# AdaLN transformer block on one core: the last batch's attention in two phases by query tiles, FFN of 384 tokens beside the second phase, and a new start of batch 0

## Chip, cores and metric

The kernel runs on one core of one Trainium2 chip. The metric is the device time in microseconds (us) of one execution. Each comparison is made between medians of executions on the same chip.

## What is computed

`x` is (4, 512, 128) in float32: 4 batches of 512 tokens of 128 features. Cut to what matters:

```python
mod = (silu(c) @ wmod).reshape(4, 6, 1, 128)
sa, ca, ga, sb, cb, gb = mod[:, 0], ..., mod[:, 5]      # ga, gb: magnitude floored at 0.25
h = layernorm(x) * (1 + ca) + sa
Q, K, V = (heads(h @ W) for W in (WQ, WK, WV))          # 16 heads of 8
score = Q @ K.T / sqrt(8) + causal_mask
x = x + ga * (softmax(score) @ V) @ WO
h = layernorm(x) * (1 + cb) + sb
c = broadcast(in_c)                                     # state, per token
for t in range(4):                                      # scan over the BATCH axis
    f = sigmoid(h[t] @ wf.T + c @ uf.T + bf)
    i = sigmoid(h[t] @ wi.T + c @ ui.T + bi)
    g = tanh(h[t] @ wc.T + c @ uc.T + bc)
    c = f * c + i * g
y = tanh(h @ wo.T + c @ uo.T + bo)                      # final c, for all 4 batches
return x + gb * y
```

The attention is causal, so a query of token tile i (128 tokens) needs keys of tiles 0 to i alone. The scan of the FFN runs over the batches, token by token: the final state of a token needs that token of all 4 batches, and the output of every batch needs the final state. Nothing of the output of any batch can therefore be made before the last batch's attention is done for those tokens.

## The kernel before

All of it is one program with five engine streams, each in an order written out by hand (`PE_ORDER`, `ACT_ORDER`, `DVE_ORDER`, `POOL_ORDER`; `max*3` means three times the step `max`, and a step's number is its count so far). An engine runs its steps strictly in that order and waits at semaphores.

Attention works in units of 4 heads (16 units, 4 for each batch). A unit has 10 banks of scores of 512 columns. Each bank is computed twice. First for the row maximum: `max` on PE (L742, bf16, 64 rows of Q and K that hold the high, middle and low parts of the floats) into one of 3 PSUM banks `ps_max`, then the masked minimum of the negated scores on DVE (L558). POOL splits a unit's maxima in three bf16 parts (`max_parts`, L349 to L352), PE transposes them (`maxT`, L812), ACT copies them to `mrow` (L455) and a DMA writes them into rows of `Qst` (L458), so that the second score product comes with the maximum already subtracted. Then `exp`: PE (L755) into one of 2 banks `ps_exp`, and ACT's exponential into `Pr` (L390). POOL zeroes the part of `Pr` above the diagonal (`mask`, L360), and `pv` on PE (L774, float32, four heads beside each other in strips of 32 columns of the array) multiplies with V and accumulates in `ps_out`. A step `pv` is one key tile of 4 heads.

Per batch come beside it: `stat1`, `rstd1`, `apply1` (layernorm on DVE and POOL), `lnT1` (4 transposes on PE, L719), `q`, `k` (L803), `v` (L808), the split of q and k in parts (ACT, DVE, POOL) and 24 DMAs that stack the parts in `Qst` and `Kst` (`load_slots`, L252); and behind it `out_copy`, `outT` (L817), `norm` (division by the sum of the exponentials), `attnT` (L822), `wo` (L828, the sum with x on DVE at L633), `stat2`, `rstd2`, `apply2`, `lnT2`, the gates `gate_f`, `gate_i`, `gate_c` (L834 the part with the state, L838 the part with h; tanh on ACT at L376) and on DVE `forget` (L527) and `state` (L532, L535). All of these steps take turns on two shared PSUM banks in the order of PE's list: a step waits until the step two places before it was drained.

The last batch is finished behind the lists, in two halves of 256 tokens (`HALVES`): `out_copy`, `outT`, `norm`, `attnT`, `wo`, layernorm and gates (L849, L888), then 8 pieces (2 halves by 4 batches) of the output: L855 and L905 (h and state with the output weights) into 8 different PSUM banks (`ps_piece`), tanh (L504), times gb (L690), transpose (L910), sum (L696), DMA (L288). By then all attention is over and all banks are free.

PE starts with 14 transposes of a constant matrix (`keep_running`, L725) and makes 7 more ahead of `lnT1` of batch 0; their results are not read.

Of the kernel before, what the change touches and what calls it, by code (L numbers as in the profile page):

```python
# [5 lines left out]
BF16 = mybir.dt.bfloat16  # L6
# [10 lines left out]
G = B * GB  # L17
# [19 lines left out]
CLEARS = 4  # L37

# [14 lines left out]
mod lnT1 q k lnT1 mod2 q max*4 v max*2 k max*7 maxT max*4 v max exp*2 max*3 exp*2 max exp*2 max maxT exp max*4 exp*2 max*2  # L53
exp*2 max*2 exp max exp*2 pv exp maxT exp max*2 pv max exp ga max*2 exp pv max exp lnT1 exp max exp pv max exp max exp max
exp pv max exp max maxT exp q exp max exp pv*2 max exp pv max exp max exp*2 max*2 k exp*2 max pv exp max exp max maxT pv max
outT pv max exp*2 max pv exp*2 max exp max*2 exp lnT1 exp max*2 exp pv max exp*2 max pv exp max*2 maxT pv*2 max*2 exp k max*2
exp max exp*2 max exp max outT exp*2 max pv max exp*2 max maxT pv exp max exp max pv max pv exp max exp max*2 v max exp*2
max*2 exp max exp pv maxT max exp*2 max pv exp max*2 q max exp*2 max pv exp pv max exp*2 max*3 exp*2 maxT c0 max exp pv max
exp attnT exp max pv exp max exp max pv*2 exp max exp max*2 exp max exp max exp outT maxT max exp*2 max pv exp max exp max*2
pv exp max*2 exp pv max exp max pv exp max wo max exp max exp pv exp max exp max maxT pv max exp pv*2 max exp max exp outT  # L60
exp max*2 exp maxT exp max exp max exp max pv exp max exp max pv exp max*2 exp pv exp max exp max pv exp max exp max maxT v
exp*2 max pv exp max exp pv outT exp max*2 exp pv exp max exp pv exp max exp attnT max exp max exp pv exp max exp max maxT wo
exp max*2 exp pv lnT2 max exp*2 max pv*2 exp max exp gate_f exp max exp pv max exp*2 max maxT gate_i exp max pv*2 max exp max
# [876 lines left out]
```

## Time and profile before

| what | value |
|---|---|
| median of 3 runs | 212.09 us (211.28 to 215.63) |
| profiled execution, its own time | 212.5 us |
| its span, first to last instruction | 210.8 us |
| mean granted TensorE clock | 0.960 |
| PE busy | 186.4 us (88%) |
| VectorE (DVE) busy | 166.8 us (79%) |
| ScalarE (ACT) busy | 130.5 us (62%) |
| GpSimd (POOL) busy | 87.1 us (41%) |

The busy times are sums over the whole span. PE's busy time takes in the modelled drain of each matmul, so PE that is shown as busy need not be streaming all of that time. The profiled execution's own time is 1.7 us above its span, which is what lies around the instructions, and 0.4 us above the median of the runs.

### The profile page before, as it was taken

The page shows a single profiled execution, that of the slowest core. Times are in us where ns is not written, and L with a number is a line of the kernel's source. Part 1 is how long each engine was busy: PE and PEld are TensorE (multiplying, and loading weights), DVE is VectorE, ACT ScalarE, POOL GpSimd, SP SyncE. Part 2 cuts the span into 40 slices and gives each one's busy share as a digit, 9 for nine tenths or more (in the row PEclk, how much of TensorE's full clock was granted, in tenths as well). Part 3 has the DMA queues.
Part 4 walks back from the last instruction along what each step waited for, and adds up shares of the span by engine and source line. Part 5 has one row for each costly group of instructions (what it writes and reads, how often), then busy time and mean ns, then how long its engine had stood idle before and what let it go on. Part 6 is the DMA issues. An engine that isn't in the chain of part 4 may idle for free.

```text
span 210.8 us, 4255 instructions
## 1 busy us (share of the span) xinstructions
PE 186.4 (88%) x1343; PEld 84.5 (40%) x1344; DVE 166.8 (79%) x681; ACT 130.5 (62%) x259; POOL 87.1 (41%) x209
## 2 busy tenths in 40 slices
PE   6675786878999989999999999999999999969893
PEld 5524231521233333343343433434334434337771
DVE  2515669799699999999999999999999844145274
ACT  5033420376487797866979677888888669321551
POOL 8450125345343874446546423646353383202100
PEclk9999997665899999999999999999999999999999
DMA  5204361333000002320002321000000000000005
GB/s 150 74 9 145 108 191 48 102 101 105 2 6 2 0 24 93 103 84 21 2 5 71 105 93 50 5 2 6 2 2 3 2 2 3 0 0 2 0 28 174
DMA packets 13759, 10.15 MB, mean 48 GB/s; under 512 B 2972, under 2 KB 13468, under 8 KB 13724
## 3 DMA queue, kind: packets, MB, share of 16 engines
q1 hardware_dynamic: 11992, 8.89, 13.2%
q10 hardware_dynamic: 1744, 0.99, 1.6%
q8 instruction: 11, 0.18, 0.4%
q14 instruction: 12, 0.10, 0.2%
HBM read 2.23 MB, written 1.05 MB: 16 GB/s over the span
## 4 chain that ended last, share of the span: by engine, by line
PE 56%; DVE 24%; ACT 10%; issue 4%; DMA 2%; ACTq 2%; POOL 1%; POOLq 0%; DVEq 0%
DVE ps_max L558 15%; PE ps_out L774 13%; PE ps_exp L755 10%; PE ps_max L742 7%; ACT Pr L390 6%; PE ps_shared L803 5%; PE ps_shared L838 3%; PE ps_shared L834 3%; DMA wmod_sb<-in_wmod 2%; DVE negm L558 2%; PE ps_shared L808 2%; PE ps_shared L719 2%; DVE z_sb L609 2%; PE ps_shared L828 1%; PE ps_max L888 1%
## 5 line engine op out<-in xcount | busy, mean ns | idle before, releaser
L558 DVE CUSTOM_DVE_ANT_0 ps_max<-ps_max,mask 128x512 f32<-128x512 f32 (+3 forms) x256 | 116.2, 525 | 5.5 <-PE ps_max L742 5.4
L390 ACT ACTIVATE Pr<-ps_exp 128x512 f32<-128x512 f32 x160 | 88.9, 601 | 28.4 <-PE ps_exp L755 24.9
L360 POOL TENSOR_SCALAR_AFFINE_SELECT Pr<-Pr 128x256 f32<-128x256 f32 (+1 forms) x96 | 44.9, 500 | 50.3 <-ACT Pr L390 50.2
L742 PE MATMUL ps_max<-Kst,Qst 64*128 64x512 bf16 (+3 forms) x256 | 57.4, 324 | 5.2 <-DVE negm L558 4.8
L755 PE MATMUL ps_exp<-Qst,Kst 64*128 64x128 bf16 (+3 forms) x256 | 55.4, 312 | 3.1 <-ACT Pr L390 2.3
L774 PE MATMUL ps_out<-Pr,Vst 128*18 128x128 f32 (+3 forms) x512 | 45.5, 444 | 0.5 <-issue 0.5
L558 DVE DVE_READ_ACCUMULATOR2_ANT negm<- 128x1 f32 x256 | 35.9, 140 | 0.0
L742 PEld LDWEIGHTS ps_max<-Kst,Qst 64*128 64x128 bf16 x256 | 17.5, 97 | 34.4 <-DVE negm L558 20.6
L755 PEld LDWEIGHTS ps_exp<-Qst,Kst 64*128 64x128 bf16 x256 | 16.6, 95 | 36.1 <-ACT Pr L390 25.3
L774 PEld LDWEIGHTS ps_out<-Pr,Vst 128*18 128x18 f32 x512 | 9.8, 96 | 15.4 <-issue 13.2
L803 PE MATMUL ps_shared<-hT,w_qkv 128*128 128x512 f32 x16 | 12.4, 879 | 0.9 <-issue 0.9
L336 POOL TENSOR_TENSOR parts_sb<-rem,parts_sb 128x512 bf16<-128x512 f32 x6 | 6.9, 1157 | 13.3 <-ACT parts_sb L406 13.3
L349 POOL CAST mparts<-negm 128x16 bf16<-128x16 f32 x16 | 3.5, 219 | 21.2 <-DVE negm L558 21.1
L445 ACT ACTIVATE parts_sb<-ps_shared 128x512 bf16<-128x512 f32 x8 | 4.8, 604 | 10.4 <-PE ps_shared L803 10.4
L527 DVE SCALAR_TENSOR_TENSOR fc<-gates,state 128x512 f32<-128x512 f32 x4 | 3.0, 748 | 9.8 <-ACT gates L376 9.8
L617 DVE TENSOR_TENSOR rem<-ps_shared,parts_sb 128x512 f32<-128x512 f32 x8 | 5.5, 689 | 6.1 <-ACT parts_sb L445 6.1
L609 DVE TENSOR_SCALAR z_sb<-x_sb,meanvar,rstd 128x128 f32<-128x128 f32 x28 | 9.7, 410 | 0.0
L838 PE MATMUL ps_shared<-h2T,ffn_wT 128*128 128x512 f32 x18 | 9.5, 610 | 0.0
L597 DVE BATCH_NORM_STATS2 stats<-x_sb 128x6 f32<-128x128 f32 x28 | 6.1, 279 | 3.6 <-DMA x_sb<-in_x 3.5
L719 PE MATMUL ps_shared<-ident,z_sb 128*128 128x128 f32 x28 | 5.4, 324 | 3.1 <-DVE z_sb L609 3.1
L440 ACT ACTIVATE hT<-ps_shared,mod 128x512 f32<-128x512 f32 x4 | 3.1, 778 | 7.8 <-PE ps_shared L719 7.8
L532 DVE SCALAR_TENSOR_TENSOR ig<-gates 128x512 f32<-128x512 f32 (+1 forms) x5 | 2.9, 583 | 6.4 <-ACT gates L376 6.4
(140 smaller groups left out, 212.3 us busy)
## 6 DMA issues: line engine op xcount, KB each, us to landing
Qst<-parts_sb SPq DMA_DIRECT2D x47, 64.0 KB, 2.1
Kst<-parts_sb SPq DMA_DIRECT2D x45, 64.0 KB, 2.1
out<-Pr SPq DMA_DIRECT2D x8, 128.0 KB, 1.8
x_sb<-in_x SPq DMA_DIRECT2D x3, 256.0 KB, 4.1
ffn_wT<-in_ffn SPq DMA_DIRECT2D x1, 512.0 KB, 3.9
wmod_sb<-in_wmod ACTq DMA_DIRECT2D x1, 384.0 KB, 5.2
Qst<-mrow ACTq DMA_DIRECT2D x16, 12.0 KB
w_qkv<-in_wqkv SPq DMA_DIRECT2D x1, 192.0 KB, 2.7
```

Source lines behind the costliest of these rows:

```text
L336: nc.gpsimd.tensor_tensor(out=parts[:, n % 2, op, 2], in0=rem[:, op], in1=parts[:, n % 2, op, 1], op=ALU.subtract).then_inc(parts_lo[op], 1)
L360: last = nc.gpsimd.affine_select(out=blocks, in_=blocks, compare_op=ALU.is_ge, fill=0.0, base=0, pattern=[[0, blocks.shape[1]], [1, P]], c ...
L390: nc.scalar.activation(Pr[:, g % 2, k], ps_exp[n % 2][:], ACT.Exp, scale=SCALE).then_inc(exp_drained, 1)
L558: last = nc.vector.tensor_tensor_reduce(out=pb[:, c0:c0 + w], in0=pb[:, c0:c0 + w], in1=mask[:, S - w:S], scale=-1.0, scalar=-MASKED, op0= ...
L609: nc.vector.tensor_scalar(z_sb[:, m % 2, i], src[:, n, i], meanvar[:, m % 2, i, 0:1], rstd[:, m % 2, 1, i:i + 1], ALU.subtract, ALU.mult). ...
L719: last = nc.tensor.transpose(pb[:, P * i:P * (i + 1)], z_sb[:, m % 2, i], ident[:])
L742: last = nc.tensor.matmul(pb[:, c0:c0 + w], Qst[head_rows(h), b % 2, (h0 + h) // 2, P * i:P * (i + 1)], Kst[head_rows(h), b % 2, (h0 + h) ...
L755: last = nc.tensor.matmul(ps_exp[n % 2][:, c0:c0 + w], Kst[head_rows(h), b % 2, (h0 + h) // 2, P * j:P * (j + 1)], Qst[head_rows(h), b % 2 ...
L774: last = nc.tensor.matmul(ps_out[CW * x:CW * x + 2 * VW, P * j:S], v, Pr[:, g % 2, bk, c0:c0 + S - P * j], start=gg == 0 and j == 0, stop= ...
L803: fills(nc.tensor.matmul(pb[:], w_qkv[:, "qk".index(kind)], hT[:, n % 2], start=True, stop=True))
L834: nc.tensor.matmul(pb[:], ffn_wT[:, 4 + i], state2[:], start=True, stop=False)
L838: fills(nc.tensor.matmul(pb[:], ffn_wT[:, i], h2T[:, n], start=n == 0, stop=True))
```

## The change

**Two phases.** Batch 3 becomes two steps: "A" has the queries of tiles 0 to 2 (384 tokens), "B" the queries of tile 3. There are now 20 units (`UNITS`): 12 of 10 banks as before, 4 of 6 banks (phase A), 4 of 4 banks (phase B). The banks stay 160, all of 512 columns, with new strips: in phase B a bank holds one head's query tile 3 against key tiles 0 to 3. Its `max` is one matmul of 512 columns, its `exp` is 4 matmuls of 128 columns. `pv` goes from 64 steps to 76, `maxT` and `max_parts` from 16 to 20, `mask` from 32 to 36; a unit of phase A writes its maxima by two DMAs.

**FFN in the lists.** The tail behind the lists is gone. `outT` to `state` of 384 tokens of batch 3 stand in the lists beside phase B, and so do two more pairs of gates. The output is now 6 pieces (`PIECES`): four of 384 tokens (one per batch), two of tile 3 for two batches each. They go through the same two shared banks (`gates`, `h`, `y`). gb is applied by DVE (`hg`) for the first four pieces, and by a matmul with a diagonal `gb_diag` for the last two.

**Start.** POOL makes the first two `rstd1` before `consts` and the clearing of V; DVE does `apply1` of batch 0 before `mod`; ACT does `silu` before it fills `Kst` and issues the small DMA of c ahead of half of x; PE does `mod2` and `v` of batch 0 before the first `max`, and `lnT1`, `q` of batch 1 behind the first banks. The transposes that only keep PE busy become 19 at the start, 4 before `lnT1`, 7 before `q` and 45 before the first `max`; and behind each of the first 12 `max` banks stands one more matmul of 512 columns into `ps_exp`, which nothing reads.

All four lists are new. Their last lines, and the first of PE:

```diff
 PE_ORDER = order("""
-mod lnT1 q k lnT1 mod2 q max*4 v max*2 k max*7 maxT max*4 v max exp*2 max*3 exp*2 max exp*2 max maxT exp max*4 exp*2 max*2
...
-exp outT lnT2 max exp*2 max pv gate_c exp max attnT max exp*2 pv exp*2 pv*2 exp*2 wo maxT pv exp*2 gate_f gate_i exp*2 gate_c
-exp*2 pv exp*2 outT lnT2 exp*2 pv*3 exp*2 gate_i gate_f pv*4 gate_c
+mod lnT1 q k mod2 v max*3 lnT1 max*4 q max*7 maxT max*2 k max*3 exp max*2 exp max exp*3 max exp maxT max exp max*2 exp max v
...
+max exp max exp pv*2 max exp max exp wo maxT pv max exp max exp gate_i gate_c exp*2 pv exp lnT2 pv*2 exp max exp maxT gate_f
+outT exp*2 pv*3 max exp*2 maxT gate_i exp max exp gate_c outT exp*2 maxT pv*8 attnT lnT2 exp*2 wo gate_c gate_f exp gate_i
+exp*2 pv lnT2 pv*2 exp*2 gate_f gate_i gate_c pv*5 outT*2 h attnT wo h y h lnT2 gates y h*2 y*2 h y*2
...
 DVE_ORDER = order("""
...
-max apply1 max*17 k max*22 q max*3 norm max*25 wo max*15 norm max*3 stat2 max*3 apply2 max*6 wo max*4 stat2 max*2 apply2
-max*4 norm max*3 forget max state wo stat2 forget apply2 state norm forget state
...
+max*2 q max*8 apply1 max*12 k max*19 q max*10 norm max*22 wo max*4 stat2 max*5 norm max*3 apply2 max*13 wo stat2 max*2 norm
+max*5 wo max apply2 max forget state max stat2 max apply2 max*2 norm forget state wo stat2 apply2 forget state forget state
+norm*2 wo hg stat2 y hg apply2 y forget hg state hg y*4
...
+WARM = {"first": 19, "lnT1": 4, "q": 7, "max": 45}
+WARM_BANKS = 12
...
+TILES = {"F": range(0, 4), "A": range(0, 3), "B": range(3, 4)}
+STEPS = ((0, "F"), (1, "F"), (2, "F"), (3, "A"), (3, "B"))
+UNITS = [(b, g, ph) for b, ph in STEPS for g in range(GB)]
+STRIPS = {
...
+    "A": (((0, 0, 0, 384), (0, 2, 384, 128)), ((1, 0, 0, 384), (1, 2, 384, 128)), ((0, 1, 0, 256), (2, 1, 256, 256)),
+          ((3, 0, 0, 384), (3, 2, 384, 128)), ((2, 0, 0, 384), (2, 2, 384, 128)), ((1, 1, 0, 256), (3, 1, 256, 256))),
+    "B": tuple(tuple((h, j, P * j, P) for j in range(NT)) for h in range(HG)),
+}
+PIECES = [((t,), TILES["A"]) for t in range(B)] + [((0, 1), TILES["B"]), ((2, 3), TILES["B"])]
...
-            keep_running(14)
+            keep_running(WARM["first"])
             for kind, n in PE_ORDER:
-                if (kind, n) == ("lnT1", 0):
-                    keep_running(7)
+                if n == 0 and kind in WARM:
+                    keep_running(WARM[kind])
                 if kind == "max":
...
                     last.then_inc(max_filled, 1)
+                    if n < WARM_BANKS:
+                        nc.tensor.matmul(ps_exp[h % 2][:], Qst[head_rows(h), b % 2, at, 0:P], Kst[head_rows(h), b % 2, at], start=True, stop=True)
                     continue
...
+                elif kind == "gates":
+
+                    b, ph = STEPS[LAST]
+                    cols = span(TILES[ph])
+                    pe.wait_ge(state_ready, BEFORE[LAST] + 2)
+                    for i in range(3):
+                        nc.tensor.matmul(pb[:, P * i:P * (i + 1)], ffn_wT[:, 4 + i], state2[:, cols], start=i == 0, stop=False,
+                                         skip_group_check=True)
+                    wait_drained(pe, "lnT2", LAST)
...
+                elif kind == "h":
+
+                    batches, tiles = PIECES[n]
+                    cols, step = span(tiles), (END_A if n < B else LAST)
+                    w = P * len(tiles)
+                    wait_drained(pe, "lnT2", step)
+                    for at, t in enumerate(batches):
+                        nc.tensor.matmul(pb[:, w * at:w * (at + 1)], ffn_wT[:, 3], h2T[:, t, cols], start=at == 0, stop=False,
+                                         skip_group_check=True)
+                    pe.wait_ge(state_ready, step + 2)
...
```

## Rows read from the trace of the kernel before

**Rows 1.** The page, busy tenths of PE and DVE in 40 slices and PE's clock

```profile
PE   6675786878999989999999999999999999969893
...
DVE  2515669799699999999999999999999844145274
...
PEclk9999997665899999999999999999999999999999
```

**Rows 2.** Windows: stretch: length, busy us (count) of each engine, clock, DMA, GB/s

```profile
24.30:56.00 31.70, 25.68 (x116) 9.64 (x118) 26.59 (x119) 12.81 (x27) 13.49 (x30) 0.73 0.32 98
...
33.90:40.30 6.40, 5.47 (x22) 2.77 (x24) 5.32 (x21) 0.90 (x2) 4.36 (x8) 0.50 0.16 54
...
44.50:54.20 9.70, 8.50 (x42) 2.16 (x40) 7.99 (x40) 5.53 (x11) 4.20 (x12) 0.50 0.25 84
...
56.00:164.00 108.00, 104.35 (x937) 41.31 (x941) 107.40 (x459) 87.28 (x178) 52.43 (x133) 1.00 0.10 33
164.00:186.40 22.40, 22.29 (x152) 9.21 (x144) 9.53 (x25) 13.25 (x25) 9.24 (x18) 1.00 0.01 2
186.40:208.10 21.70, 18.07 (x93) 14.07 (x92) 13.62 (x45) 8.73 (x19) 1.99 (x4) 1.00 0.10 30
```

**Rows 3.** Timeline from 163 to 168 us: start, us, engine, line, operation [idle before]

```profile
164.38 0.69 DVE L532 SCALAR_TENSOR_TENSOR ig<-gates 128x512 f32<-128x512 f32 x1
...
166.50 0.69 DVE L633 TENSOR_TENSOR x_sb<-ps_shared,x_sb 128x512 f32<-128x512 f32 x1 [0.71 <-PE ps_shared L828]
...
166.72 0.41 PE L774 MATMUL ps_out<-Pr,Vst 128*18 128x128 f32 x8
...
167.06 0.39 PE L755 MATMUL ps_exp<-Qst,Kst 64*128 64x384 bf16 x4
...
167.22 0.87 DVE L597 BATCH_NORM_STATS2 stats<-x_sb 128x6 f32<-128x128 f32 x4
```

**Rows 4.** Timeline of PE alone, 170 to 184 us

```profile
171.02 0.39 PE L755 MATMUL ps_exp<-Qst,Kst 64*128 64x512 bf16 x2
171.34 1.12 PE L834 MATMUL ps_shared<-state,ffn_wT 128*128 128x512 f32 x2
...
175.14 0.66 PE L817 MATMUL ps_shared<-ident,oT 128*128 128x128 f32 x4
...
178.12 0.59 PE L755 MATMUL ps_exp<-Qst,Kst 64*128 64x384 bf16 x4
178.64 1.12 PE L834 MATMUL ps_shared<-state,ffn_wT 128*128 128x512 f32 x2
...
180.46 1.02 PE L834 MATMUL ps_shared<-state,ffn_wT 128*128 128x512 f32 x2
```

**Rows 5.** The chain that ended last: start us, us, what

```profile
72.85 1.38 DVE z_sb L609 x4
...
135.37 0.95 PE ps_shared L808 x8
```

**Rows 6.** Timeline of the end, columns as in 3

```profile
187.16 0.65 ACT L486 ACTIVATE oT<-ps_out 128x256 f32<-128x256 f32 x2
...
207.02 1.08 DVE L696 TENSOR_TENSOR Pr<-ps_max,x_sb 128x256 f32<-128x256 f32 x3
```

**Rows 7.** Waits of DVE, 22 to 56 us: total us, times, longest

```profile
DVE ps_max L558 <- PE ps_max L742: 5.0, 4, 1.8
```

**Rows 8.** Timeline of the start, columns as in 3

```profile
1.60 3.25 PE L725 MATMUL ps_exp<-ident 128*128 128x128 f32 x14 [1.60 <-POOL ident L304]
...
4.44 0.38 DVE L600 BATCH_NORM_AGGREGATE meanvar<-stats 128x2 f32<-128x6 f32 x4
...
11.53 3.75 PE L803 MATMUL ps_shared<-hT,w_qkv 128*128 128x512 f32 x4 [0.92 <-issue]
...
22.96 1.03 PE L742 MATMUL ps_max<-Kst,Qst 64*128 64x512 bf16 x4
...
25.64 2.07 PE L808 MATMUL ps_shared<-w_qkv,hT 128*128 128x128 f32 x8
```

More of the change, by code:

```diff
@@ L84 @@
+halve_u rstd1 mask max_parts mask lo_q mask max_parts lo_k mask max_parts mask*2 max_parts lo_k mask*2 max_parts mask*2
+max_parts mask lo_q mask max_parts mask*2 max_parts mask max_parts mask*2 rstd2 mask max_parts mask max_parts mask max_parts
+mask*3 rstd2 max_parts*2 mask*2 max_parts mask*2 rstd2 max_parts mask*2 rstd2 mask*2 rstd2
 """, {"lo_q": 1, "lo_k": 1})
-SHARED = ("mod", "mod2", "c0", "ga", "lnT1", "q", "k", "v", "maxT", "outT", "attnT", "wo", "lnT2",
-          "gate_f", "gate_i", "gate_c")
@@ L102, in exp_bank @@
-def exp_bank(k):
-    return bank_strips(k)
-def max_bank(k):
-    return [(h, NT - 1 - j, c0, w) for h, j, c0, w in bank_strips(k)]
-def strip(h, j):
-    return next((k, c0) for k in range(NBANK) for hh, jj, c0, _ in exp_bank(k) if (hh, jj) == (h, j))
+SHARED = ("mod", "mod2", "c0", "ga", "lnT1", "q", "k", "v", "maxT", "outT", "attnT", "wo", "lnT2", "gate_f", "gate_i", "gate_c",
+          "gates", "h", "y")
+SHARED_AT = {w: n for n, w in enumerate([w for w in PE_ORDER if w[0] in SHARED])}
+TILES = {"F": range(0, 4), "A": range(0, 3), "B": range(3, 4)}
@@ new lines @@
+MASKS_TO = [sum(v < u for v, _ in MASKS) for u in range(NU + 1)]
+ROWS_TO = [sum(2 if ph == "A" else 1 for v, (_, _, ph) in enumerate(UNITS[:u + 1]) if v % 2 == u % 2) for u in range(NU)]
+PVS = [(u, j) for u, (_, _, ph) in enumerate(UNITS) for j in range(TILES[ph][-1] + 1)]
+BEFORE = [max([-1] + [e for e in range(s) if STEPS[e][0] == b - 1 and set(TILES[STEPS[e][1]]) & set(TILES[ph])])
+          for s, (b, ph) in enumerate(STEPS)]
+END_A = STEPS.index((B - 1, "A"))
+PIECES = [((t,), TILES["A"]) for t in range(B)] + [((0, 1), TILES["B"]), ((2, 3), TILES["B"])]
@@ new lines, with span, tile_slice, queries @@
+NORMS = [(kind[-1], n) for kind, n in DVE_ORDER if kind in ("stat1", "stat2")]
+NORM_TILES = [list(range(NT)) if which == "1" else list(TILES[STEPS[n][1]]) for which, n in NORMS]
+Z_TO = [sum(len(t) for t in NORM_TILES[:m]) for m in range(len(NORMS) + 1)]
+def span(tiles):
+    return slice(P * tiles[0], P * (tiles[-1] + 1))
+def tile_slice(tiles):
+    return slice(tiles[0], tiles[-1] + 1)
+def queries(ph, j):
+    return slice(P * max(j, TILES[ph][0]), P * (TILES[ph][-1] + 1))
+def max_bank(ph, k):
+    if ph == "B":
+        return [(k, NT - 1, 0, S)]
+    return [(h, TILES[ph][-1] - j, c0, w) for h, j, c0, w in STRIPS[ph][k]]
@@ L501, in _ @@
[L501 to L504 removed]
+                        tanh_gate(gates[:, i, cols], src[:, cols], i).then_inc(done, 1)
         @block.vector
```

556 lines of the change are left out of this document (259 added, 297 removed), and 3 rows, old and new, of the table STRIPS.

## Prediction

> **What bounds the kernel now.** I read the page's tenths first, then windows, then the order of time at the seams. The tenths show three stages [rows 1]: a start up to about 56 us in which neither PE nor DVE is full and PE's clock drops; a long middle with both at nine tenths; and from 164 us a stretch in which DVE falls to four tenths. The windows give them sizes [rows 2]. From 56 to 164 us DVE is busy for 107.4 of 108.0 us: its 124 banks of maxima and the layernorms set the pace, and PE, with 104.4 us shown, is close behind. From 164 to 186.4 us PE is busy for 22.3 of 22.4 us and DVE for 9.5: no maxima are left, but 18 `exp`, 12 `pv` and six gates are. From 186.4 us on nothing is full: a chain of small steps of batch 3 on all engines, 18.1 us of PE in 21.7. The last maximum ends at 164.4 us, where `ig` starts [rows 3], so 46.4 us of the span lie behind it. The change can gain there and at the start, and can lose in the middle.
>
> **After the last maximum.** Both kernels end with a stretch where PE alone is the bound, then a chain. For the new list I count what PE has between its last `max` and its last `pv`. A whole gate is 1.82 us (two starts of gates, 178.64 and 180.46, with both products between) [rows 4]; four whole ones and three of 384 columns (1.37 each) are 11.4. Ten `exp` banks at 0.26 (178.12 to 178.64 is two) are 2.6 [rows 4]. Sixteen `pv` steps of 128 columns at 0.34 (166.72 to 167.06) are 5.4 [rows 3]. Transposes and `wo` of 384 tokens, `outT` and one `maxT` are about 2.3, with 0.66 as the upper bound of four transposes [rows 4]. That is 21.7. Ten of these banks are now four matmuls of 128 columns each, which the trace never shows in a row. The bounds: 0.16 us a bank, as two whole banks took from 171.02 to 171.34 [rows 4], and 4 times 0.12 as in `v` (8 matmuls in 0.95) [rows 5], so minus 1.0 to plus 2.2; I take plus 0.7, nearer to plain banks. So 22.4 us: the same as before, by chance, with other work in it. The last `pv` would then end at 186.4 us in the old frame.
>
> Behind it only tile 3 is left. In the old kernel the same chain (copy, transposes, division, `wo`, layernorm, gates, state, output) went from 187.16 to 208.10, 20.9 us [rows 6], in two halves and eight pieces, and 2.7 us more to the end of the span (its DMAs). In the new one each step has a quarter of the tokens, but four pieces of 384 columns stand between the steps on PE. PE's own work there is `h` 4 times 1.37 and 2 times 0.91, `gates` 1.37, 16 small matmuls of `y` at 0.12 to 0.25, and four short transposes: 11.6 us. That is the lower end, 20.9 the upper. Stepping through the new lists with these durations I find PE waiting at `wo` (ACT has an `h` to do first), at `lnT2`, at `h` number 3 (its bank is free only after the third tanh of `gates`) and at the last two `h` and `y`, where each waits for the drain two places before. I take 15.1, and 3.1 us for the DMAs, since the last sum now releases two of them. So 18.2 us behind the last `pv`: 204.6 us against 210.8, **minus 6.2**, bounds minus 10 to plus 0.
>
> **Ahead of the last maximum.** DVE's list has more work there now: `wo` of batch 2 (0.69), `stat2` of batch 2 (0.87 and 0.38), `apply2` of batch 2 (1.38) and both parts of `state` 0 (1.4) [rows 3, 5, 8]. In the middle, where DVE is the bound, all of it counts: **plus 4.8 us**. Masks, `max_parts` and copies added for the four extra units lie on POOL and ACT, which have gaps (52.4 and 87.3 busy of 108 us [rows 2]): taken at nothing; if the cover failed, the path from a unit's last maximum to its first `exp` would show on PE.
>
> PE also gets more before the last `max`: 8 more `exp` (2.1), more `pv` (3.4), `gate_f` and `gate_i` of batch 1 (3.6), `wo` and transposes of batch 2 (about 1.5), 10.6 us in 4.8 us more of time. The stage shows 3.7 us of PE idle in 108 [rows 2], but the shown busy time holds drains, and two banks whose heads lie on different halves of the array pass in 0.32 instead of 0.52 us [rows 4], so PE can be packed tighter than it is. The bounds are 0 (all packed) and 5.8 (nothing packed). I take **plus 1.0**, since DVE hardly ever waited in that stage.
>
> **The start.** From 24.3 to 56 us DVE is busy 26.6 of 31.7 us [rows 2], and 5.0 us of waiting in that stretch is for PE's `max`, in 4 waits [rows 7]. The granted clock is 0.50, so 1.2 GHz, from 33.9 to 40.3 and from 44.5 to 54.2 us [rows 2]; PE was shown busy for 25.7 of the 31.7 us, so it had gaps when the clock fell. Before 30 us the record says 1.00, but the durations say half speed: the eight matmuls of `v` take 2.07 us at 25.64 and 0.95 at 135.37 [rows 5, 8]. With PE at 2.4 GHz from the first bank on, DVE would get its banks in time, and up to 5.1 us come back. The extra matmuls of the first 12 banks cost at most 0.2 to 0.4 us each on PE under DVE's 0.65 to 0.8 us a bank: hidden at the full clock, barely not at the half. Whether the first bank moves depends on the 45 transposes. `q` and `k` end at 15.3 [rows 8]; then `mod2` and `v`, each eight matmuls: 4.1 us at the half clock, 1.9 at the full one; then 45 transposes of 0.23 (14 in 3.25 us) or half of that: 10.4 or 5.2 us. So the first bank comes at 22.4 or at 29.8 instead of 22.96 us [rows 8]. PE is then without a gap from about 10 us on, which it never was before in the start, so I take the full clock and no shift of the first bank. Moving `rstd1`, `apply1` and the memsets lets `hT` come some tenths earlier, which the 7 transposes ahead of `q` take back. I leave 1.1 us for DVE's waits that stay: **minus 4.0**, bounds minus 5.6 to plus 6.8.
>
> The Trainium skill speaks against this step: "TensorE: Matmul & The Clock Gate", section "Part 4: PE-mode transpose", says that transposes do not count as work for the clock gate, so that the higher level does not engage for them. No stretch of this trace settles it, as the 21 transposes before 10 us are short and all at half speed; the rule is the third rival below.
>
> **The sum.** 210.8 minus 6.2, plus 4.8, plus 1.0, minus 4.0 gives a span of 206.4 us. The profiled execution lies 1.7 above its span and 0.4 above the median, so 1.3 is added: **207.7 us**.
>
> **The rivals.**
> *Everything packs.* PE takes the added work in the middle at no cost, DVE's start is gapless (minus 5.1), and the end chain runs at 16 instead of 18.2 us. For it: two banks in 0.32 us. Against: PE must then be at its limit for 110 us, waiting for nobody. 210.8 - 8.4 + 4.8 - 5.1 + 1.3 = 203.4 us.
> *The clock is not held.* It rises during the 45 transposes, and falls again behind bank 12 when only `max` with gaps is left, as it did at 33.9 us. The start's gain is gone, the rest stays: 211.7 us; with half of the start's gain, 209.7.
> *The transposes run at half clock, slower than before.* The place is the 45 transposes ahead of the first `max`: they take 10.4 us, the first bank comes at 29.8 instead of 23, 6.8 us late, and DVE, which has nothing else to do, moves as a whole. 210.8 - 6.2 + 5.8 + 6.8 + 1.3 = 218.5 us. It beats the old kernel as soon as the clock rises before about half of the transposes. Named beside it is the page's rule above.
> *PE becomes the bound of the middle.* If nothing packs, the 1.0 becomes 5.8: 212.5 us. Against it stands that PE's list was followed at nine tenths with DVE never waiting.
>
> **How the numbers follow.** Chances: the forecast (205 to 210 us) 0.42; all packs 0.24; the clock not held 0.17; PE the bound of the middle 0.10; transposes at half clock 0.07. The range leaves out the last one, the top of the one before and the best of the second: 202.0 to 213.0 us. Two per cent, about what a measurement of this kernel can tell from no change, are 4.2 us: faster is below 207.9, slower above 216.3. The forecast sits at that border, so it gives half of its chance to faster; with all of "all packs" and a little of the others this is 0.48 faster, 0.45 the same, 0.07 slower.
>
> **What would show it.** The first `max` starts near 23 us and DVE is at nine tenths from there; the granted clock stays at 1.00 from then on. The last maximum ends at about 166 us (164.4 plus 5.8 minus 4.0). PE is full from there to the last `pv` at 188, and some 18 us follow. I am wrong if the first bank is late by microseconds, if DVE waits for `ps_max` in the middle for more than 2 us in total, if banks of phase B take 0.5 us, or if the end chain is shorter than 16 us.

## The result, and the profile after

The changed kernel takes 210.84 us in the median (209.14 to 213.02), the old one beside it 212.25 us (211.07 to 216.0): ratio 0.9934, 95% interval 0.9909 to 0.9958. So it is faster by 1.4 us, where 4.4 were forecast (207.7 us from 212.1). The profiled execution took 209.46 us, its span 207.3 us; that of before 212.5 and 210.8. Some executions fall into a slower state, over 1.5% above the fastest of their kernel: medians and ranges here are of all executions, the ratios are of the others alone.

The page of after, busy tenths as in [rows 1]:

```profile
PE   6788979998999998999999999999999999998883
...
DVE  1672999979999999999999999998988828333352
...
PEclk9999985579999999999999999999999999999999
```

A slice is 5.2 us. DVE reaches nine tenths in the fifth slice, in [rows 1] in the seventh and for good in the ninth, and PE no longer has a weak start. The new thing is in slices 28 to 33, about 140 to 171 us: DVE falls to eight tenths in four of them and to two in the last, in which the last maximum ends, while PE stays at nine. Windows, columns as in [rows 2]; first three of before that rows 2 lacks (cut at the starts of banks 0, 35 and 120 and at the end of the last maximum), then after, cut in the same way, with the end split at the last `pv`; last the stretch of after behind bank 120 once more, in three parts:

```profile
24.30:57.70 33.40, 27.39 (x127) 10.14 (x130) 28.29 (x126) 13.52 (x28) 13.49 (x30) 0.74 0.30 94
57.70:126.10 68.40, 65.71 (x599) 25.67 (x592) 68.33 (x292) 54.48 (x113) 33.97 (x86) 1.00 0.14 46
126.10:164.50 38.40, 37.44 (x342) 15.35 (x345) 37.87 (x161) 32.59 (x66) 18.46 (x47) 1.00 0.04 11
```

```profile
20.60:29.90 9.30, 7.88 (x41) 2.56 (x38) 9.26 (x39) 2.17 (x4) 0.83 (x4) 1.00 0.56 170
29.90:43.50 13.60, 12.90 (x50) 5.39 (x51) 11.87 (x49) 6.80 (x13) 7.22 (x15) 0.50 0.07 23
43.50:51.40 7.90, 6.92 (x53) 1.93 (x50) 7.87 (x41) 6.86 (x16) 4.79 (x12) 1.00 0.31 100
51.40:119.80 68.40, 66.56 (x583) 23.68 (x581) 68.00 (x294) 54.98 (x111) 35.93 (x87) 1.00 0.17 55
119.80:168.65 48.85, 48.35 (x459) 22.76 (x456) 42.84 (x176) 37.99 (x84) 27.55 (x77) 1.00 0.03 8
168.65:188.20 19.55, 19.27 (x212) 11.24 (x210) 9.03 (x22) 12.06 (x24) 4.40 (x10) 1.00 0.01 2
188.20:207.30 19.10, 13.14 (x70) 9.03 (x70) 7.37 (x23) 5.13 (x13) 0.81 (x2) 1.00 0.18 55
```

```profile
119.80:139.60 19.80, 19.44 (x193) 8.75 (x189) 19.34 (x96) 15.56 (x35) 11.31 (x33) 1.00 0.05 17
139.60:150.70 11.10, 10.96 (x105) 5.46 (x103) 10.24 (x40) 7.86 (x20) 6.32 (x18) 1.00 0.01 3
150.70:168.65 17.95, 17.95 (x166) 8.55 (x165) 13.26 (x42) 14.57 (x31) 9.91 (x27) 1.00 0.01 2
```

Read them in pairs. Banks 35 to 120 take 68.4 us in both, with DVE full. The stretch from bank 120 to the last maximum grows from 38.4 to 48.85 us, and in it PE is busy for all but 0.5 us, and DVE for 42.84 us. The parts tell more: up to 139.6 us, where bank 140 starts, both engines are full, and only behind it does DVE fall back while PE has no gap left. What follows the last maximum shrinks from 46.3 to 38.65 us. The reductions of DVE, counted off in order, 512 columns to a bank, give the start of each bank, and the two profiles compare like this:

| stretch | forecast | before | after | difference |
|---|---|---|---|---|
| start of the span to bank 120 | -4.0 | 126.14 | 119.79 | -6.35 |
| bank 120 to end of last maximum | +5.8 | 38.32 | 48.86 | +10.5 |
| last maximum to end of span | -6.2 | 46.34 | 38.65 | -7.7 |

Bank 140 starts at 144.1 us before and at 139.65 after, so of the 10.5 us 1.9 lie between banks 120 and 140, and 8.6 behind.

DVE's waits, as in [rows 7], first before from 57.7 to 164.5 us, then after from 119.8 to 168.7 us:

```profile
DVE ps_max L558 <- PE ps_max L742: 0.4, 1, 0.4
```

```profile
DVE ps_max L601 <- PE ps_max L770: 2.6, 3, 1.9
DVE x_sb L696 <- PE ps_shared L868: 0.9, 2, 0.6
DVE ig L575 <- ACT gates L417: 0.9, 1, 0.9
DVE z_sb L653 <- POOL rstd L347: 0.8, 1, 0.8
```

DVE waited for 0.4 us between 57.7 and 164.5 us; now it waits for 5.2 us, half for `ps_max`, the rest for what PE delivers late through other engines. PE's sequencer shows the same from the other side. Its waits for a weight load, after, from 51.4 to 119.8 us and then from 119.8 to 168.65 us:

```profile
PEld ps_max L770 <- DVE negm L601: 13.4, 27, 0.8
...
PEld ps_max L770 <- DVE negm L601: 2.4, 4, 0.8
```

Ahead of bank 120 the weights of a `max` often wait until DVE frees a bank. Behind it that nearly stops: PE no longer has a lead there. But the old kernel shows the same fall, from 57.7 to 126.1 us and then from 126.1 to 164.5 us:

```profile
PEld ps_max L742 <- DVE negm L558: 9.0, 19, 0.8
...
PEld ps_max L742 <- DVE negm L558: 0.8, 3, 0.4
```

So behind bank 120 PE had next to no lead before the change put anything there. This is a second place in the trace of before, beside PE's nine tenths, that speaks against room on PE.

The start of after, PE alone, answering to [rows 8]:

```profile
8.69 0.93 PE L752 MATMUL ps_exp<-ident 128*128 128x128 f32 x7
9.77 1.95 PE L840 MATMUL ps_shared<-hT,w_qkv 128*128 128x512 f32 x4 [0.15 <-issue]
12.28 1.05 PE L830 MATMUL ps_shared<-silu_sb,wmod_sb 128*128 128x4 f32 x8 [0.56 <-DVE rem L661]
13.19 1.14 PE L845 MATMUL ps_shared<-w_qkv,hT 128*128 128x128 f32 x8
14.16 5.08 PE L752 MATMUL ps_exp<-ident 128*128 128x128 f32 x45
20.09 0.39 PE L770 MATMUL ps_max<-Kst,Qst 64*128 64x512 bf16 x2 [0.85 <-DMA Qst<-parts_sb]
```

`q` and `k` take 1.95 us where they took 3.75, the 45 transposes 5.08, and the first `max` is then held by a DMA, not by PE. The end, PE alone, with three places behind the last maximum and the last two products of the chain:

```profile
170.77 1.94 PE L811 MATMUL ps_out<-Pr,Vst 128*18 128x128 f32 x64
172.65 0.55 PE L861 MATMUL ps_shared<-ident,attn 128*128 128x128 f32 x3
...
173.56 0.41 PE L786 MATMUL ps_exp<-Qst,Kst 64*128 64x128 bf16 x8
173.90 0.94 PE L868 MATMUL ps_shared<-wo_gated,attnT 128*128 128x128 f32 x6
...
202.84 0.61 PE L911 MATMUL ps_shared<-gb_diag,h_out 128*128 128x128 f32 x4
203.66 0.68 PE L911 MATMUL ps_shared<-gb_diag,h_out 128*128 128x128 f32 x4 [0.21 <-ACT h_out L537]
```

### The profile page after: what moved, and what is told of

The parts are those of the page before. It is cut to its first block, busy times and chain, and to the rows that moved or that the text cites. A ratio compares the mean times of both kernels' runs of the same rounds, so it can differ in the third digit from the quotient of the medians.

```text
span 207.3 us, 4796 instructions
## 1 busy us (share of the span) xinstructions
PE 191.3 (92%) x1562; PEld 90.3 (44%) x1562; DVE 165.1 (80%) x672; ACT 132.4 (64%) x270; POOL 90.6 (44%) x229
## 4 chain that ended last, share of the span: by engine, by line
PE 46%; DVE 39%; DMA 4%; issue 4%; ACT 3%; SPq 2%; ACTq 0%; DVEq 0%
DVE ps_max L601 27%; PE ps_out L811 9%; PE ps_exp L786 7%; PE ps_max L770 6%; DVE negm L601 5%; PE ps_shared L923 5%; PE ps_shared L919 4%; DMA wmod_sb<-in_wmod 2%; PE ps_shared L868 2%; SPq L282 2%; PE ps_shared L890 2%; DVE z_sb L653 2%; DMA Qst<-parts_sb 2%; PE ps_shared L894 2%; PE ps_shared L840 2%
## 5 line engine op out<-in xcount | busy, mean ns | idle before, releaser
L431 ACT ACTIVATE Pr<-ps_exp 128x512 f32<-128x512 f32 x160 | 89.5, 600 | 27.6 <-PE ps_exp L786 21.4
L770 PE MATMUL ps_max<-Kst,Qst 64*128 64x512 bf16 (+3 forms) x256 | 55.9, 315 | 3.7 <-DVE negm L601 2.2
L786 PE MATMUL ps_exp<-Qst,Kst 64*128 64x128 bf16 (+3 forms) x304 | 55.4, 287 | 2.3 <-ACT Pr L431 1.5
L786 PEld LDWEIGHTS ps_exp<-Qst,Kst 64*128 64x128 bf16 x304 | 17.7, 95 | 27.9 <-ACT Pr L431 18.3
L387 POOL CAST mparts<-negm 128x16 bf16<-128x16 f32 (+2 forms) x20 | 4.3, 214 | 40.0 <-DVE negm L601 39.8
L811 PEld LDWEIGHTS ps_out<-Pr,Vst 128*18 128x18 f32 x608 | 12.3, 96 | 14.8 <-issue 12.8
L752 PE MATMUL ps_exp<-ident 128*128 128x128 f32 x75 | 10.9, 311 | 1.6 <-POOL ident L334 1.6
L923 PE MATMUL ps_shared<-h2T,ffn_wT 128*128 128x512 f32 (+1 forms) x24 | 11.7, 574 | 0.0
L752 PEld LDWEIGHTS ps_exp<-ident 128*128 128x128 f32 x75 | 10.2, 163 | 1.6 <-POOL ident L334 1.6
L840 PE MATMUL ps_shared<-hT,w_qkv 128*128 128x512 f32 x16 | 9.6, 695 | 0.2 <-issue 0.2
L346 POOL TENSOR_SCALAR rstd<-meanvar 128x4 f32<-128x4 f32 (+2 forms) x9 | 2.5, 280 | 16.1 <-DVE meanvar L644 16.0
L919 PE MATMUL ps_shared<-state,ffn_wT 128*128 128x512 f32 (+1 forms) x18 | 9.0, 580 | 0.2 <-DVE state L578 0.2
```

The costliest lines, as they stand in the source:

```text
L431: nc.scalar.activation(Pr[:, u % 2, k], ps_exp[n % 2][:], ACT.Exp, scale=SCALE).then_inc(exp_drained, 1)
L752: nc.tensor.transpose(ps_exp[1][:, 0:P], ident[:], ident[:])
L770: last = nc.tensor.matmul(pb[:, c0:c0 + w], Qst[head_rows(h), b % 2, at, P * i:P * (i + 1)], Kst[head_rows(h), b % 2, at, 0:w], start=True ...
L786: last = nc.tensor.matmul(ps_exp[n % 2][:, c0:c0 + w], Kst[head_rows(h), b % 2, at, P * j:P * (j + 1)], Qst[head_rows(h), b % 2, at, queri ...
L811: last = nc.tensor.matmul(ps_out[CW * x:CW * x + 2 * VW, to], v, Pr[:, u % 2, bk, c0:c0 + to.stop - to.start], start=gg == 0 and j == 0, s ...
L840: fills(nc.tensor.matmul(pb[:], w_qkv[:, "qk".index(kind)], hT[:, n % 2], start=True, stop=True))
```

## The experiments

Every ratio is against the kernel before on the same chip. The changed kernel's 0.9934 is the mark for those built from it; a difference of 0.01 is 2.1 us. The two intervals together leave a difference from the changed kernel open by 0.004 (0.8 us) at best, and by more where a kernel ran only 4 to 6 times. Starts of banks and ends in the profiled executions, us:

| kernel | ratio (95% interval) | bank 0 | bank 40 | bank 80 | bank 120 | last maximum ends | span |
|---|---|---|---|---|---|---|---|
| before | 1 | 24.3 | 61.3 | 94.9 | 126.1 | 164.5 | 210.8 |
| changed | 0.9934 (0.9909 to 0.9958) | 20.6 | 55.0 | 88.9 | 119.8 | 168.7 | 207.3 |
| start_alone | 0.9851 (0.9817 to 0.9885) | 21.0 | 56.4 | 91.7 | 122.9 | 161.2 | 209.2 |
| phases_alone | 1.0125 (1.0087 to 1.0163) | 23.4 | 60.2 | 93.8 | 124.7 | 173.5 | 212.2 |
| no_warm | 1.0019 (0.9989 to 1.0049) | 21.7 | 57.3 | 91.2 | 122.1 | 170.9 | 209.6 |
| before_warm | 1.0141 (1.0081 to 1.02) | 27.2 | 62.5 | 96.3 | 127.5 | 165.8 | 212.1 |
| hold_clock | 0.9898 (0.9853 to 0.9942) | 20.3 | 54.3 | 89.0 | 120.2 | 169.0 | 207.7 |
| start_hold | 0.9822 (0.9774 to 0.9869) | 22.5 | 55.2 | 90.5 | 121.8 | 160.1 | 206.6 |
| fill_late | 0.9989 (0.9959 to 1.002) | 20.8 | 55.2 | 90.0 | 121.1 | 172.0 | 210.6 |
| fill_mid | 0.9972 (0.9938 to 1.0006) | 21.1 | 55.4 | 89.4 | 121.9 | 170.7 | 210.1 |
| dve_late | 0.9994 (0.9967 to 1.0022) | 20.9 | 56.5 | 90.4 | 121.3 | 171.3 | 210.6 |
| dve_mid | 1.0126 (1.0057 to 1.0194) | 20.6 | 55.4 | 89.4 | 125.1 | 173.9 | 212.6 |
| fill_gates | 1.0049 (1.0019 to 1.008) | 21.1 | 56.7 | 90.6 | 121.5 | 172.0 | 211.5 |
| lean_gates (leaves a part out) | 0.983 (0.9724 to 0.9936) | 21.4 | 55.8 | 90.6 | 121.7 | 169.5 | 206.6 |
| fill_qkv | 1.0032 (0.999 to 1.0073) | 22.0 | 56.8 | 92.5 | 124.2 | 173.0 | 212.2 |
| before_qkv | 1.016 (1.0072 to 1.0249) | 23.2 | 60.2 | 95.2 | 127.4 | 165.7 | 211.9 |
| small_mid | 1.0249 (1.0203 to 1.0295) | 21.6 | 56.2 | 90.1 | 127.8 | 176.7 | 215.3 |

### The two halves of the change, each alone

**start_alone.** The old kernel, with the change's order of the lists up to bank 60 and its transposes and extra matmuls; behind it the old lists.

```
-            keep_running(14)
+            keep_running(WARM["first"])
...
+                    if n < WARM_BANKS:
+                        nc.tensor.matmul(ps_exp[h % 2][:], Qst[head_rows(h), b % 2, (h0 + h) // 2, 0:P],
+                                         Kst[head_rows(h), b % 2, (h0 + h) // 2], start=True, stop=True)
```

> The old kernel with the whole new start: all four lists follow the changed kernel's up to bank 60, with its 75 transposes, 12 extra matmuls, memsets and DMA order, and the old kernel's from there, tail included. Theory A (the start wins and the two phases give most of it back, since PE is the bound of the late middle): the start's gain seen in the profile, 6.3 us at bank 120, stays to the end; 205 to 207.5 us in the median, ratio 0.965 to 0.978. Theory B (the start wins that much only in executions in which the clock rises early, and in the median little): 210 to 211 us, ratio above 0.99. Theory C (what DVE gains early it loses again where PE becomes the bound from 164 us on): 208 to 210 us.

**phases_alone.** The changed kernel with the old lists up to bank 60, the old 21 transposes and no extra matmul (`WARM = {"first": 14, "lnT1": 7}`, `WARM_BANKS = 0`).

> The changed kernel with the old start: the old lists up to bank 60, 14 and 7 transposes, no extra matmuls; from there the new lists with both phases. Theory A: slower than the old kernel by 2.5 to 4 us (profile of the change: 10.6 us lost between banks 120 and 159, 7.7 won behind), ratio 1.012 to 1.02. Theory B, with the forecast's terms (minus 6.2, plus 4.8, plus 1.0): between minus 1 and plus 1 us, ratio 0.995 to 1.005.

The start alone gives 1.5%, 3.2 us, less than its Theory A and more than B had; over all of its 12 executions the median is 209.65 us against 211.47, 0.9%. The phases alone cost 1.25%, 2.7 us, the lower edge of Theory A. Together that is 0.5 us of gain; the changed kernel has 1.4, and the intervals allow for that difference (1.1 us either way). The spliced start carries a price of its own: from bank 60 to 120 it takes 47.6 us (75.39 to 122.94) against 46.2 before (79.99 to 126.14), and start_hold, further down, has the same lists and takes 47.5. In the profiled execution of start_alone, 1.3 us above its median, what follows the last maximum takes 1.7 us more than before, with the clock at 0.50 for 3.4 us of it; in start_hold, with the same end, it takes 0.2 us more, so Theory C, that the end takes the gain back, isn't borne out. Behind bank 120 phases_alone takes 87.5 us to the end of its span, the changed kernel 87.5, the old one 84.7: the phases' loss is in the trace where the median has it, and doesn't depend on the start.

### The start and the clock

**no_warm.** The changed kernel in its own order, with the old 21 transposes and no extra matmul.

> The changed kernel with 14 and 7 transposes and none ahead of q and max, and without the 12 extra matmuls; the lists are untouched. If the early clock is what the new start lives on: the first bank no earlier than 21 us, the clock at 0.50 or matmuls at double length for 8 us more than in the changed kernel, 2.5 to 4.5 us slower than it. Rival, the clock does not matter since DVE sets the pace and the reordering brings the gain: within 1 us of the changed kernel.

**before_warm.** The old lists, with only the 75 transposes and the 12 extra matmuls.

> The old kernel, its lists as they were, with only the 75 transposes (21 before) and the 12 extra maxima matmuls of the change. If the start's gain is the clock's, most of the gain of the start alone (ratio 0.985) shows: 0.985 to 0.992. If it is the reordering's (first bank 3.7 us earlier; without the warm-ups it still came 2.6 us earlier in the changed kernel), 0.995 to 1.005, as the 45 transposes then stand in the way of the first bank.

**hold_clock.** The changed kernel with the `max` matmuls of banks 12 to 39 issued twice.

```
-                    for h, i, c0, w in max_bank(ph, k):
+                    for h, i, c0, w in max_bank(ph, k) * (2 if n in TWICE else 1):
```

> The changed kernel with each max matmul of banks 12 to 39 issued twice into the same place (4 to 6 us of PE work more at the full clock). In the profile of the change the clock fell to 0.50 at 29.9 us, behind the last of the 12 extra matmuls, and rose at 43.5. Theory A: the clock stays at 1.00, DVE's 2 us of waiting in that stretch goes, the last bank moves up by it, 1 to 2.5 us faster than the changed kernel. Rival: DVE is the bound there at either clock, so nothing or a loss of up to 1 us from the added work.

The warm-ups without the order lose 1.4%, more than either theory had; the order without the warm-ups is level with the old kernel, 1.8 us slower than the changed one, between its two expectations. PE of before_warm:

```profile
16.50 1.15 PE L721 MATMUL ps_shared<-ident,z_sb 128*128 128x128 f32 x4 [3.15 <-DVE z_sb L611]
17.45 1.71 PE L798 MATMUL ps_shared<-silu_sb,wmod_sb 128*128 128x4 f32 x8
19.05 2.05 PE L808 MATMUL ps_shared<-hT,w_qkv 128*128 128x512 f32 x2
20.89 5.81 PE L727 MATMUL ps_exp<-ident 128*128 128x128 f32 x45
26.63 0.39 PE L744 MATMUL ps_max<-Kst,Qst 64*128 64x512 bf16 x2
```

and of no_warm:

```profile
10.92 3.75 PE L840 MATMUL ps_shared<-hT,w_qkv 128*128 128x512 f32 x4 [0.92 <-issue]
14.47 1.78 PE L830 MATMUL ps_shared<-silu_sb,wmod_sb 128*128 128x4 f32 x8
16.11 2.05 PE L845 MATMUL ps_shared<-w_qkv,hT 128*128 128x128 f32 x8
20.93 1.03 PE L770 MATMUL ps_max<-Kst,Qst 64*128 64x512 bf16 x4 [2.77 <-DMA Kst<-parts_sb]
```

In the old order PE waits 3.15 us for the second layernorm ahead of the first `max`, and the 45 transposes then stand in its way. In the new order that layernorm comes behind three banks, PE is through with `v` at 18.16 and waits 2.77 us for the DMA: the transposes fill a gap that is there anyway. With them the clock is at 2.4 GHz for `q` and `k`, 1.95 instead of 3.75 us, which brings the DMA's data earlier too. Holding the clock further (hold_clock) came out 0.4% below the changed kernel with overlapping intervals: not settled. Its profile can't settle it either. Bank 60 starts 0.7 us earlier than in the changed kernel (73.3 against 74.0), but then the clock shows 0.50 from 84.6 to 88.1 us, and banks 60 to 100 take 32.2 instead of 31.0 us.

### Is PE the bound behind bank 120?

**fill_late** and **fill_mid.** The same doubling for banks 140 to 159, and for 80 to 99.

> The changed kernel with the matmuls of banks 140 to 159 of the maxima issued twice: 20 banks of extra TensorE work at 0.16 to 0.22 us each (two banks pass in 0.32 to 0.43 us in the trace of after), 3.2 to 4.4 us. Theory A (TensorE is the bound from about bank 143 to the last pv, so nothing packs): all of it moves the end, plus 3 to 4.5 us (+1.4 to +2.1%). Rival B (VectorE's list, 4.8 us longer, and waits in the chain set the stretch, TensorE merely looks full because its records hold drains): plus 0 to 1.5 us, the extra matmuls lie under VectorE's 0.65 us a bank.

> The same doubling for banks 80 to 99 instead: the same 3.2 to 4.4 us of TensorE work, in the stretch where VectorE is busy at 0.99. Theory A: VectorE is the bound there and TensorE has slack, but TensorE's backlog may be carried to the late stretch; if the lists leave it no backlog, plus 0 to 1 us. Rival C (TensorE is the bound of the whole kernel behind bank 50, VectorE only seems to be): plus 3 to 4.5 us as in the late place.

**dve_late.** A memset on DVE behind each of banks 140 to 159.

```
                     last.then_inc(max_drained, 1)
+                    if n in IDLE_BANKS:
+                        nc.vector.memset(spare[:, n % 12], 0.0)
```

> The changed kernel with one VectorE memset of 128x256 elements on a tile that nobody reads behind each of the banks 140 to 159: 20 times 0.1 to 0.3 us of VectorE work, 2 to 6 us. Theory A: VectorE waits for TensorE for 5 us in this stretch, so little of it is seen at the end: plus 0 to 1.5 us. Rival B: it all counts, plus 2 to 6 us.

All three cost about 1 us: plus 1.2, 0.8 and 1.3 us over the changed kernel, each give or take 0.8. The doublings were the wrong probe: they ran beside `exp` matmuls on the other half of the array, and banks 140 to 159 took 30.2 instead of 28.3 us, 0.1 us a bank. Only dve_late tells something: 5.4 us of work (20 memsets at 272 ns) for 1.3 us of time, so DVE had slack there, behind bank 140.

```profile
L608 DVE MEMSET spare<- 128x256 f32 x20 | 5.4, 272 | 0.0
```

**fill_gates** and **lean_gates.** Whole-array products that can't run beside another, added and taken out. lean_gates leaves the state's share out of the gates of batches 1 and 2.

```
-                        nc.tensor.matmul(pb[:, cols], ffn_wT[:, 4 + i], state2[:, cols], start=True, stop=False)
+                        for again in ((True, False) if n == 1 else (False,)):
+                            nc.tensor.matmul(pb[:, cols], ffn_wT[:, 4 + i], state2[:, cols], start=True, stop=again)
```

```
+                        if n not in (1, 2):
+                            nc.tensor.matmul(pb[:, cols], ffn_wT[:, 4 + i], state2[:, cols], start=True, stop=False)
...
```

> The changed kernel with the product with the state issued twice in the gates of batch 1: 3 products more, 2.6 us of TensorE work on the whole array that can't run beside another one, behind bank 158. (The doubled maxima of an earlier run cost only about 0.1 us each, because they ran beside exp matmuls on the other half of the array.) Theory A: plus 2.2 to 2.8 us. Rival B: plus 0 to 1 us.

> The changed kernel without the product of ffn_wT with the state in the gates of batches 1 and 2 (the product with h2T stays, so the gates of these two batches lack the state's share): 6 products of 512 columns less at 0.86 us each, 5.2 us of TensorE work, all behind bank 157. Theory A (TensorE is the bound from about bank 120 to the last pv and everything that the change puts there counts in full): minus 4 to minus 5.2 us, the stretch from the last maximum to the last pv some 3.5 us shorter, and the start of the last maximum earlier by about 1.7 us (two of the products lie ahead of it). Rival B (the hand-overs between the engines set the pace there): minus 0 to minus 2 us.

Adding 2.6 us costs 0.0115 of 212.2, 2.4 us: all of it, and in the trace 1.7 us of it lies ahead of the last maximum and 0.85 behind, where the products stand. DVE's wait for `ps_max` behind bank 120 is 4.4 instead of 2.6 us:

```profile
DVE ps_max L601 <- PE ps_max L770: 4.4, 4, 2.8
```

Taking 5.2 us out gives 0.0104, 2.2 us (the interval is wide); in the trace bank 120 to the last `pv` takes 65.7 (121.72 to 187.4) instead of 68.4 us (119.79 to 188.16). PE's new waits there take the rest back:

```profile
PE ps_shared L854 <- ACT gates L417: 1.0, 1, 1.0
PE ps_shared L920 <- DVE state L578: 0.8, 1, 0.8
PE ps_exp L786 <- ACT Pr L431: 0.3, 1, 0.3
```

So PE is the bound behind bank 140, where dve_late and the gates were probed, with hand-overs (a shared bank, the state) that take over when some 3 us of its work are gone. Theory A holds for work added and overrates work removed. Between banks 120 and 140, where PE is busy for 19.44 of 19.80 us and DVE for 19.34, nothing was probed.

### Did the middle have slack?

**fill_qkv** and **before_qkv.** The matmuls of `q`, `k`, `v` of batch 2 twice, in the changed kernel and in the old one.

```
-                    fills(nc.tensor.matmul(pb[:], w_qkv[:, "qk".index(kind)], hT[:, n % 2], start=True, stop=True))
+                    for _ in range(2 if n == 2 else 1):
+                        last = nc.tensor.matmul(pb[:], w_qkv[:, "qk".index(kind)], hT[:, n % 2], start=True, stop=True)
+                    fills(last)
...
```

> The changed kernel with the matmuls of q, k and v of batch 2 issued twice: 2.9 us more of TensorE work on the whole array, around banks 44, 50 and 102, where VectorE is busy at 0.99. If VectorE is the bound there and TensorE catches up: plus 0 to 1 us. If TensorE has no slack there either (both engines at their limit, and what is added to TensorE's list is still owed at the end of the middle): plus 2 to 3 us.

> The old kernel with the matmuls of q, k and v of batch 2 issued twice, 2.9 us of TensorE work around banks 44, 50 and 81 (in the changed kernel this cost 2.1 us in the median and 2.6 us between the banks in the trace). Theory A2 (the old middle has no slack on TensorE either, the reading of 'VectorE never waits' as slack was the error): plus 2 to 3 us, ratio 1.009 to 1.014. Rival (the old middle has slack and only the new lists use it up): plus 0 to 1 us, ratio 1.000 to 1.005.

**small_mid** and **dve_mid.** A transpose of the identity ahead of each of banks 80 to 99; dve_late's memsets behind banks 80 to 99.

```
+                    if 80 <= n < 100:
+                        nc.tensor.transpose(pb[:, 0:P], ident[:], ident[:])
```

> The changed kernel with one transpose of the identity (128x128) ahead of the matmuls of each of the banks 80 to 99: 20 times 0.11 to 0.17 us on the whole array, 2.2 to 3.4 us in small steps. If only the total counts (TensorE has no slack at all): plus 2 to 3.4 us over the changed kernel. If the size of a step counts (a step of 1 us outlasts the cover of the three banks, small ones are absorbed): plus 0 to 1 us.

> The changed kernel with one VectorE memset of 128x256 elements (0.27 us each, 5.4 us) behind each of the banks 80 to 99. If VectorE is at its limit in the middle: plus 4 to 5.4 us, against 1.3 us for the same work behind banks 140 to 159. If TensorE alone is the bound there too: plus 0 to 1.5 us.

In the changed kernel there was none on either engine; in the old one PE had little or none, and DVE, busy for 107.4 of 108.0 us [rows 2], wasn't probed. fill_qkv costs 2.1 us (give or take 1.0), and banks 40 to 50 take 11.4 us instead of 9.7, 100 to 110 take 8.3 instead of 7.4: each step shows at once and is never won back. In before_qkv the same steps add 1.2 and 0.9 us between the banks, 2.1 of the 2.9 us added, and the median rises by 3.4 us (1.5 to 5.3). dve_mid costs 4.1 us for 5.4 us of work, 4.8 in the trace from bank 80 to 120, against 1.3 us for the same memsets behind bank 140. small_mid costs 6.7 us, more than its expectation allowed; small steps of this kind aren't absorbed either. Its PE:

```profile
89.12 0.33 PE L769 MATMUL ps_max<-ident 128*128 128x128 f32 x1
89.39 0.39 PE L772 MATMUL ps_max<-Kst,Qst 64*128 64x512 bf16 x1
89.39 0.39 PE L788 MATMUL ps_exp<-Qst,Kst 64*128 64x384 bf16 x2
89.71 0.33 PE L769 MATMUL ps_max<-ident 128*128 128x128 f32 x1
89.97 0.39 PE L772 MATMUL ps_max<-Kst,Qst 64*128 64x512 bf16 x1
```

A transpose takes 0.27 us here (89.12 to 89.39, 89.71 to 89.97), where 45 in a row took 0.113 each. So small_mid adds more work than was meant, and whether a long step costs time because PE has no room at all, or because three banks can't cover 1 us of it, is not separated: in the trace of fill_qkv DVE waits 1.6 us for `ps_max` and 1.2 us for POOL's parts of the maxima. For moving whole steps into the middle the outcome is the same.

### A kernel that beats both

**start_hold.** start_alone with hold_clock's doubling: the new start, the old rest.

> The old kernel with the new start (as in the earlier run of the start alone, ratio 0.985) and each matmul of the maxima of banks 12 to 39 issued twice, as a candidate that beats both kernels. If the granted clock of 0.50 from 29 to 50 us costs what it cost in the changed kernel (there the doubling gave another 0.4 per cent), the ratio is 0.975 to 0.985, about 207 to 208.5 us. If the clock's fall there costs nothing, or the extra matmuls cost more than it, 0.985 to 0.995.

0.9822 (0.9774 to 0.9869, 6 executions) is the best complete kernel of the study, below the changed one's interval. Its clock stays at 1.00 in the stretch where the changed kernel shows 0.50:

```profile
31.10:55.20 24.10, 22.76 (x175) 10.15 (x174) 23.80 (x109) 16.01 (x33) 13.37 (x30) 1.00 0.18 60
```

Against start_alone the step is not resolved; against the changed kernel most of it is that the phases are not there.

## Why the prediction was wrong

**The step that failed** is "I take plus 1.0, since DVE hardly ever waited in that stage", PE's added work ahead of the last maximum. Its own upper bound, 5.8, was about the value: 10.6 us of work were added to PE, and the stretch from bank 120 to the last maximum is 10.5 us longer, 8.6 of them behind bank 140. Little or nothing packed. That the two numbers agree to 0.1 is in part chance: `c0` and `wo` of batch 0, some 1.7 us of PE's work, moved from ahead of bank 120 to behind it, and three of the eight added `exp` stand ahead of it. What happened is the rival "PE becomes the bound of the middle", given 0.10 and 212.5 us. The two reasons for packing didn't carry. "Two banks in 0.32 us" was already in use: the old list pairs `max` and `exp` on different halves all along, so what the change adds (gates, `wo`, transposes on the whole array, `pv`) has nothing to pair with. And that DVE never waits says that DVE has no slack; it says nothing for PE, which before_qkv shows to have had little or none either. The old page had the hint: PE at nine tenths in all of the middle [rows 1], 104.4 of 108.0 us [rows 2].

The Trainium skill, "Perfetto Trace Analysis", section "Identifying the Most-Contended Engine", says that TensorE's matmul busy share doesn't tell how near it is to its limit and points to the share of peak FLOPs reached (MFU) and to the weight loads' busy share instead. By the weight loads PE would have had much headroom, between banks 35 and 120 (23.7 of 68.4 us after, 25.7 before) and from there to the last maximum (22.8 of 48.85 us after); here the matmul share was the truer sign for added work, as before_qkv and fill_gates show.

**The middle's other term**, 4.8 us of DVE work, can't be seen by itself: behind bank 140, where the growth is, DVE is no longer the bound. The waits the forecast gave as a sign against itself (more than 2 us for `ps_max` in the middle) are there, 2.6 us. Its mark for the last `pv`, 188 us, was met (188.2) by luck: the stretch of the failed step took 4.7 us more than forecast, the start and PE's work behind the last maximum as much less.

**After the last maximum**: forecast minus 6.2, measured minus 7.7. The forecast should have read minus 5.8: its 22.4 us are counted from 164.0 us, the edge of a window, while the last maximum ends at 164.4. PE from there to the last `pv` took 19.5 instead of the 22.4 us forecast. Two prices were too high: an `exp` bank of phase B, four matmuls, costs 0.17 us (two banks from 173.56 to 173.90), nearly the lower bound of 0.16, where 0.33 was taken; and a `pv` step of 128 columns costs 0.24 us (eight from 170.77 to 172.65), where a single step's 0.34 with its drain was taken. Ten banks and sixteen steps make 1.6 and 1.6 us. The chain behind it took 19.1 us for 18.2 forecast. Sound in mechanism, off in size, and part of it only moves with the failed step: work that PE does ahead of the last maximum is not there behind it.

**The start**: forecast minus 4.0, and minus 6.35 in the two profiles, of which 3.7 is the first bank, said not to move. What was missed is `q` and `k` at full clock ("q and k end at 15.3"; they end at 11.7, and at 12.1 to 13.7 in the eleven other profiles with this start). The size from one pair of profiles is too large, though: nine executions with this start have bank 40 at 55.0 to 56.8 us (mean 55.9, the profiled one the earliest), three with the old start at 60.2 to 61.3 (mean 60.6, the profiled one the latest). So some 4.7 us are the start's, and no_warm (57.3) puts about 3.3 of them on the order and 1.4 on the warm-ups. With 4.7 instead of 6.35 the terms give minus 4.7 plus 10.5 minus 7.7, minus 1.9 us, beside the measured minus 1.4. In the same way 4.7 less the splice's 1.4 is 3.3 us, beside start_alone's 3.2.

**The rivals.** "The clock is not held" came true in part: the granted clock is 0.50 from 29.9 to 43.5 us, soon after the last extra matmul, yet this cost less than forecast: DVE is busy 11.87 of 13.60 us there, 1.7 us idle. In start_hold, with the clock at 1.00 from the first bank on, banks 12 to 35 take 20.5 us against the changed kernel's 22.2, 1.7 less. "Transposes at half clock" is refuted: 45 took 5.08 us, not 10.4, and in the profiled execution the clock was at its full level for `q` and `k` already, with 34 transposes and the four small products of `mod` ahead of them. In dve_mid it rose during the first 19 transposes, ahead of which PE had done nothing: they took 3.69 us there, 4.31 in the changed kernel, and the four products behind them 0.58 us, where they take 0.99 at half the clock (no_warm). The Trainium skill's rule ("TensorE: Matmul & The Clock Gate", "Part 4: PE-mode transpose") that they don't count for the gate isn't borne out here. "Everything packs" is refuted by fill_gates.

## What to carry to other kernels

When two engines both stand at nine tenths, that the one never waits is no sign that the other has room: add a step of known length to the engine in question and see whether it is won back, before moving work there. Take a step of the kind that will move: the doubled maxima ran beside other work and told nothing. A change that shortens the tail by moving work ahead of it pays only for what lands in real gaps; here 7.7 us won behind were paid for with 10.5 us ahead, and the gain came from a start that could have been had alone. Read a start's size from several executions, and count a warm-up as free only where a trace shows PE waiting for something else.

## What the hardware showed beside that

- A whole-array transpose between 64-row bf16 matmuls takes 0.27 us against 0.113 in a row; 20 of them cost 6.5 us between banks 80 and 100 (22.6 instead of 16.1 us), 5.4 by their own length; that the rest is pairing of the halves that was lost is likely but not shown. The Trainium skill, "TensorEngine Tiling (Array Packing)", "Key Properties", says that a change of tiling mode drains TensorE; the 0.27 against 0.113 us fits that.
- A second `max` of 512 columns beside an `exp` on the other half costs 0.1 us (30.2 against 28.3 us for twenty of them in fill_late).
- The level of the clock in the start differs from one execution of the same code to the next; in profiles with the changed kernel's code up to there its low stretch ended anywhere from 43.5 to 52.1 us.
- The clock can fall in the middle too. In hold_clock, fill_late and lean_gates it shows 0.50 for 3.4 us from about 85 us on, though PE had not been idle for more than 0.4 us at a time just before, and banks 60 to 100 take 32.2 instead of 31.0 us; the other profiles of the same steps don't show it. So a span of these three isn't compared with one of the others.
